# One kernel layer: z split in its own layout and turned by a DMA, the keys multiplied in both halves at once

### Which function is being tuned?

```python
xn = layernorm(x)                                   # without gamma, beta
h = layer_norm(xn) * gamma + beta
keys = h @ Wk.T + bk;  values = h @ Wv.T + bv
kw = exp((keys @ Wka.T + bka) / sqrt(256))
kw = kw / cumsum(kw, axis=1)                        # over the tokens
attn = cumsum(kw * keys, axis=1) * values
xq, xs = mx_quantize(xn)                            # blocks of 32, grid of FP6 E2M3
wq, ws = mx_quantize(wf)
out = x + attn + (xq * xs) @ (wq * ws).T + bf
```

### Which lines change?

z is normalised two tiles ahead in place of one. ScalarE rounds z to f16 in its own layout and GpSimd subtracts; one DMA transpose turns both parts. Only the first two tiles are still turned by TensorE. The multiplies of the keys take both halves in one instruction and write in place. The values' product gets the bank that the turned z had. x has 12 slots, loads are issued ahead of the store of a step, and the statistics run 6 tiles ahead.

```diff
-X_RING = 8
+X_RING = 12
-AHEAD = 5
+AHEAD = 6
...
+            def turn_z(n, k):
...
+                    sp.wait_ge(zlo_done, ready)
+                    wait(sp, val_done, read)
+                    sp.dma_start_transpose(z_turned[:, (k + 1) % Z_RING].rearrange("p a j h t -> p (a j h) t"),
+                                           z_parts[:, (k + 1) % 2].rearrange("p a j d -> p (a j d)")).then_inc(z_in[(k + 1) % Z_RING], 16)
...
+            def step(n, k):
+                turn_z(n, k)
+                turn_d(n, k)
+                load_next(n, k)
+                store(n, k)
...
                 if 2 <= k < B:
...
                     value(0)
-                    turn_z(0)
                     value(1)
-                    turn_z(1)
                     feed(0)
                     feed(1)
...
+                def z_high():
+                    if runs(n, 2):
+                        wait(act, z_done, n + 3)
+                        if k + 2 >= 4:
+                            wait(act, *z_landed(n, k))
+                        copy(z_parts[:, k % 2, 0], z[:, k % 2], zhi_done)
...
-                if k > 2:
+                if k > 1:
                     weight(0)
                     normalise(0)
                     normalise(1)
                     take_keys(0)
+                    d_high()
                     weight(1)
                     log_sum(0)
                     inv_sum(0)
+                    take_keys(1)
+                    log_sum(1)
+                    inv_sum(1)
                     normalise(2)
                     normalise(3)
-                    log_sum(1)
-                    take_keys(1)
-                    inv_sum(1)
-                    z_high(0)
-                    z_high(1)
+                    z_high()
                     guess()
-                    d_high()
...
+                def z_low(off=2):
+                    if runs(n, off):
+                        m, q = n + off, (k + off) % 2
+                        wait(pool, zhi_done, m - 1)
+                        pool.tensor_tensor(z_parts[:, q, 1], z[:, q], z_parts[:, q, 0], ALU.subtract).then_inc(zlo_done, 1)
+
+                def weigh_keys():
                     if runs(n, 0):
...
+                        wait(pool, w_done, 2 * n + 2)
+                        wait(pool, keys_done, 2 * n + 2)
+                        pool.tensor_tensor(keys[:, i], keys[:, i], w[:, i], ALU.mult).then_inc(kw_done, 1)
+
+                def divide():
                     if runs(n, 0):
...
+                        wait(pool, kw_done, n + 1)
+                        wait(pool, inv_done, 2 * n + 2)
+                        pool.tensor_tensor(keys[:, i], keys[:, i], sums[:, i], ALU.mult).then_inc(pin_done, 1)
...
-                quantise()
...
-                weigh_keys(0)
-                divide(0)
-                if k > 2:
-                    dequantise()
-                weigh_keys(1)
-                divide(1)
-                d_low()
+                if k > 1:
+                    quantise()
                     dequantise()
+                    d_low()
+                    weigh_keys()
+                    divide()
+                    z_low()
```

More of the change, by code:

```diff
@@ L159, in build @@
         xd = sb("xd", [P, 2, J, D])
-        z_hi = sb("z_hi", [P, Z_RING, H, S], F16)
-        z_lo = sb("z_lo", [P, Z_RING, H, S], F16)
+        z_parts = sb("z_parts", [P, 2, 2, J, D], F16)
+        z_turned = sb("z_turned", [P, Z_RING, 2, J, H, P], F16)
         d_parts = sb("d_parts", [P, 2, 2, J, D], F16)
@@ L220, in build @@
         zt_done = sem("zt_done")
+        zhi_first = sem("zhi_first")
+        zlo_first = sem("zlo_first")
+        z_in = [sem(f"z_in{k}") for k in range(Z_RING)]
         d_in = [sem(f"d_in{k}") for k in range(2)]
@@ L257, in grouped @@
                 return 2, 4
-            return (0, GROUP) if k > 0 and k % GROUP == 2 else None
+            return (0, GROUP) if k > 0 and k % GROUP == 1 else None
         def groups_before(n, k):
-            return k + 2 if k <= 0 else (n - 2) // GROUP + 3
+            return k + 2 if k <= 0 else (n - 1) // GROUP + 3
         def runs(n, off):
@@ L310, in _ @@
                     sp.dma_start(b_col[:, m, :], src.rearrange("(h p) -> p h", p=P)).then_inc(s_cols, 16)
-            for n in range(1, X_RING):
+            for n in range(1, 8):
                 if n >= UNROLL:
@@ L315, in _ @@
                 load(n, n, n % UNROLL)
+            def turn_z(n, k):
+                if runs(n, 1) and k + 1 >= 2:
+                    ready, read = n, 2 * (n - 3) + 2
+                    if not isinstance(n, int):
+                        for value in (ready, read):
+                            sp.compute_val(value)
+                    sp.wait_ge(s_cols, 16 * 4)
+                    sp.wait_ge(zlo_done, ready)
+                    wait(sp, val_done, read)
+                    sp.dma_start_transpose(z_turned[:, (k + 1) % Z_RING].rearrange("p a j h t -> p (a j h) t"),
+                                           z_parts[:, (k + 1) % 2].rearrange("p a j d -> p (a j d)")).then_inc(z_in[(k + 1) % Z_RING], 16)
             def turn_d(n, k):
@@ new lines, in load_next @@
+            def load_next(n, k):
+                if isinstance(n, int) and (n < 0 or n + X_RING - 3 >= B):
+                    return
+                if k < 3:
+                    for m in ((8,), (9,), (10, 11))[k]:
+                        sp.wait_ge(x_in[m % UNROLL], 16 * (m // UNROLL))
+                        load(m, m, m % UNROLL)
+                    return
+                s = (k - 3) % UNROLL
+                was_stored, was_loaded = 16 * ((n - 3) // UNROLL) + 16, 16 * ((n - 3) // UNROLL) + 48
+                if not isinstance(n, int):
+                    for value in (was_stored, was_loaded):
+                        sp.compute_val(value)
+                sp.wait_ge(stored[s], was_stored)
+                sp.wait_ge(x_in[s], was_loaded)
+                sp.dma_start(xs[:, (n - 3) % X_RING], x[n + X_RING - 3].rearrange("(j p) d -> p j d", p=P)).then_inc(x_in[s], 16)
@@ L412, in turn_tiles, with product @@
                 last.then_inc(done, 1)
-            def product(bank, m, h, hi, lo, done):
+            def product(bank, m, h, turned, done):
                 for f in range(H):
                     rows = slice(h * P, (h + 1) * P)
-                    pe.matmul(bank[:], w_hi[m][:, f, rows], hi[:, f, :], start=(f == 0), stop=False)
-                    pe.matmul(bank[:], w_hi[m][:, f, rows], lo[:, f, :], start=False, stop=False)
-                    last = pe.matmul(bank[:], w_lo[m][:, f, rows], hi[:, f, :], start=False, stop=(f == H - 1))
+                    pe.matmul(bank[:], w_hi[m][:, f, rows], turned[:, 0, :, f], start=(f == 0), stop=False)
+                    pe.matmul(bank[:], w_hi[m][:, f, rows], turned[:, 1, :, f], start=False, stop=False)
+                    last = pe.matmul(bank[:], w_lo[m][:, f, rows], turned[:, 0, :, f], start=False, stop=(f == H - 1))
                 last.then_inc(done, 1)
@@ L442, in turn_z @@
                 def turn_z(f):
[L443 to L449, removed]
+                    if f == 0:
+                        wait(pe, z_done, k + 2)
+                        wait(pe, zlo_first, 2 * (k + 1))
+                    elif k == 0:
+                        wait(pe, w_done, 2)
+                    turn_tiles(T if f == 0 else G[2], [z[:, (k + 1) % 2, j, f * P:(f + 1) * P] for j in range(J)], zt_done)
                 def turn_back(pair):
@@ L463, in score @@
                     if runs(n, 0):
-                        zs = k % Z_RING
                         if h == 0:
-                            wait(pe, zlo_done, 2 * n + 2)
+                            if k < 2:
+                                wait(pe, zlo_first, 2 * k + 2)
+                            else:
+                                wait(pe, *z_landed(n, k))
                             if k == 0:
                                 pe.wait_ge(s_wlo[ATT], 1)
[L470 to L474, removed]
+                        wait(pe, w_done, 2 * (n - 1) + 1 + h)
+                        product(G[2 * h], ATT, h, z_turned[:, k % Z_RING], att_done)
                 def key(h):
                     if runs(n, 0):
-                        zs = k % Z_RING
                         if k == 0:
@@ L483, in key @@
                                 pe.wait_ge(s_wlo[VAL], 1)
-                        if k == 1:
-                            pe.wait_ge(keys_done, 1 + h)
-                        if h == 0:
+                        if h == 0 and k > 1:
                             wait(pe, attn_done, 2 * (n - 2) + 2)
-                        product(G[2 * h + 1], KEY, h, z_hi[:, zs], z_lo[:, zs], key_done)
+                        else:
+                            wait(pe, keys_done, 2 * (n - 1) + 1 + h)
+                        product(G[2 * h + 1], KEY, h, z_turned[:, k % Z_RING], key_done)
                 def value(h):
                     if runs(n, -1):
```

(180 more changed lines are left out.)

195 lines of the change are left out of this document (63 added, 132 removed).

### What does the profiler show before the change?

The page is one execution under the profiler, slowest core; times in us unless marked ns, Lnnn a source line. Parts: engine busy times, 40 slices in busy tenths (PEclk is TensorE's granted clock), DMA queues, the critical chain, the costliest instruction groups (busy, mean ns, idle before and its releaser), DMA issues.

```text
span 459.8 us, 8229 instructions
## 1 busy us (share of the span) xinstructions
PE 424.4 (92%) x2533; PEld 260.7 (57%) x2533; DVE 408.7 (89%) x831; ACT 298.5 (65%) x509; POOL 363.2 (79%) x249
## 2 busy tenths in 40 slices
PE   4785598999999999999999999999999999999985
PEld 2542364566566566666666556666566665666653
DVE  4899999998998999999999999999999998777771
ACT  3364376666677676667677767666767777766630
POOL 3589567898797888888788888898888888888960
PEclk9998799999999999999999999999999999999998
DMA  6902124554344544543444443554355443433323
GB/s 186 306 1 46 29 56 101 138 137 119 112 107 124 137 111 117 137 129 113 123 135 100 130 131 97 137 137 118 110 137 137 110 121 87 61 84 93 87 73 115
DMA packets 102996, 52.03 MB, mean 113 GB/s; under 512 B 68800, under 2 KB 102976, under 8 KB 102976
## 3 DMA queue, kind: packets, MB, share of 16 engines
q1 hardware_dynamic: 102976, 51.79, 42.3%
HBM read 18.22 MB, written 16.78 MB: 76 GB/s over the span
## 4 chain that ended last, share of the span: by engine, by line
DVE 39%; PE 37%; issue 11%; DMA 8%; DVEq 1%; SPq 1%; POOL 1%; ACT 0%; POOLq 0%
PE product L418 9%; PE product L420 8%; PE product L419 8%; DVE w_sum L1021 6%; DVE xs L1041 5%; DVE z_lo L952 5%; DVE zero_bank L1046 4%; DVE bn L962 4%; DVE pooled L1026 4%; DMA xs<-in_L_attn_hidden_states 3%; PE result_bank L458 3%; DMA result<-xs 3%; PE result_bank L438 2%; PE result_bank L436 2%; PE result_bank L437 2%
## 5 line engine op out<-in xcount | busy, mean ns | idle before, releaser
L418 PE MATMUL product<-z_hi,w_hi 128*128 128x512 f16 x384 | 146.9, 383 | 13.6 <-DVE attn L1034 6.7
L419 PE MATMUL product<-z_lo,w_hi 128*128 128x512 f16 x384 | 146.7, 382 | 0.0
L420 PE MATMUL product<-z_hi,w_lo 128*128 128x512 f16 x384 | 146.7, 382 | 0.0
L811 POOL TENSOR_TENSOR pooled_in<-keys_w,w_sum_inv 128x512 f32<-128x512 f32 x64 | 81.5, 1274 | 39.8 <-ACT w_sum_inv L627 34.3
L609 ACT ACTIVATE w<-product,att_bias,att_scale 128x512 f32<-128x512 f32 x64 | 49.7, 777 | 87.1 <-PE product L420 86.4
L800 POOL TENSOR_TENSOR keys_w<-keys,w 128x512 f32<-128x512 f32 x64 | 81.4, 1271 | 16.8 <-ACT keys L615 16.7
L1021 DVE TENSOR_TENSOR_SCAN w_sum<-w,zero_bank 128x512 f32<-128x512 f32 x64 | 77.7, 1214 | 6.9 <-ACT w L609 5.5
L1026 DVE TENSOR_TENSOR_SCAN pooled<-pooled_in,zero_bank 128x512 f32<-128x512 f32 x64 | 75.9, 1188 | 2.0 <-POOL pooled_in L811 2.0
L823 POOL TENSOR_TENSOR d_parts<-xd,d_parts 128x1024 f16<-128x1024 f32 x32 | 68.2, 2130 | 7.8 <-ACT d_parts L576 7.8
L438 PE MATMUL result_bank<-w_lo,d_turned 128*128 128x256 f16 x256 | 71.1, 278 | 0.0
L436 PE MATMUL result_bank<-w_hi,d_turned 128*128 128x256 f16 x256 | 71.1, 278 | 0.0
(11 more groups left out here) (99 smaller groups left out, 598.6 us busy)
## 6 DMA issues: line engine op xcount, KB each, us to landing
xs<-in_L_attn_hidden_states SPq DMA_DIRECT2D x32, 512.0 KB, 3.4
result<-xs SPq DMA_DIRECT2D x31, 512.0 KB, 3.0
d_turned<-d_parts SPq DMA_TRANSPOSE x32, 4.3
result<-xs SPq DMA_DIRECT2D x2, 256.0 KB, 2.2
wka_nat<-in_L_attn_Wka SPq DMA_DIRECT2D x1, 256.0 KB, 2.6
w_nat<-in_L_attn_Wk SPq DMA_DIRECT2D x1, 256.0 KB, 3.0
w_nat<-in_L_ffn_weight SPq DMA_DIRECT2D x1, 256.0 KB, 5.2
w_nat<-in_L_attn_Wv SPq DMA_DIRECT2D x1, 256.0 KB, 5.4
```

The source lines that it names most:

```text
L418: pe.matmul(bank[:], w_hi[m][:, f, rows], hi[:, f, :], start=(f == 0), stop=False)
L419: pe.matmul(bank[:], w_hi[m][:, f, rows], lo[:, f, :], start=False, stop=False)
L420: last = pe.matmul(bank[:], w_lo[m][:, f, rows], hi[:, f, :], start=False, stop=(f == H - 1))
L811: pool.tensor_tensor(pooled_in[:, i, h], keys_w[:, i, h], w_sum_inv[:, i, h], ALU.mult).then_inc(pin_done, 1)
```

### How long did it take before?

| | |
|---|---|
| time of the profiled execution | 461.66 us |
| its span | 459.8 us |
| granted TensorE clock, mean | 0.985 of full speed |
| TensorE, matmul | 424.4 us, 92% |
| VectorE | 408.7 us, 89% |
| GpSimd | 363.2 us, 79% |
| ScalarE | 298.5 us, 65% |
| DMA queue q1 | 51.79 MB, 42.3% of 16 engines |
| ScalarE, mean of one of 128x512 | weight (Exp) 0.777, keys 0.762, Ln of the sum 0.62, Exp of it 0.62 us |

### Did it help?

Run time went up by 10.9%.

With the change the kernel takes 513.35 us (median of 4 runs, 512.9 to 513.7) against 463.25 us before (also 4 runs): a ratio of 1.109 (95% interval 1.105 to 1.112), 50.1 us slower. The profiled execution took 512.9 us, its span is 511.1 us.

The account below looks back on a forecast made before the run. TensorE was taken to bound the kernel before, at 12.9 us a tile; a GpSimd-ScalarE loop would take 14.6. Over some 29 tiles 1.7 us each is 49 us, with the ends about +42: 505 us, range 484 to 518.

Parts of the forecast that it names:

- What bounds the kernel before: Middle of the run: TensorE, busy 286.03 of 290 us, sets the 12.9 us period; without turning matmuls it could go below 12.
- The six operations: GpSimd's work per tile after the change, 1.91 + 1.91 + 2.13 + 2.13 + 2 x 2.35 = 12.8 us, no wait counted.
- The wait for d_hi: GpSimd idles between dequantising and d_lo while ScalarE makes d_hi: 1.05 us plus a hand-over each way, giving about 14.0 us.
- The chain on ScalarE: After d_hi: second weight, Ln, Exp, second keys, about 2.8 us before GpSimd's multiplies; d_lo covers 2.1, giving 14.6 us.
- The two ends: Step 1 carries more GpSimd work, the last two steps less; the total becomes about +42 us, against 49 us over the tiles.
- The way to a faster kernel: Wide multiplies at 1.9 us, ScalarE's part hidden: GpSimd at 12 us, about 445 us; chance of over 0.5% faster 0.06.

### Why it became slower, and how the prediction did

**The main cause.** GpSimd became the engine that sets the period, and it has to stand still in each round. Before, a tile took 12.90 us, set by TensorE, and GpSimd worked for 11.0 us of it. The change put the subtraction for z_lo (2.14 us) on GpSimd and saved 0.37 us there by the wide multiplies, so its work is 12.81 us a tile. The order then puts the subtraction for d_lo right behind the dequantising that ScalarE's d_hi needs, so GpSimd waits for 1.29 us, and again for 0.45 us for the second half of the keys. With some 0.1 us of other hand-overs that makes 14.64 us a tile, and 28 steps of 1.74 us more are 48.7 of the 51.3 us between the spans. Two runs show it from both sides. With the subtraction for z_lo moved between dequantising and d_lo, and nothing taken away (the two DMA turns were issued in the other order too), both gaps went, the period was 12.91 us in the mean and the kernel took 467.8 us in place of 513.35. With that subtraction cut to 32 of 1,024 columns where it was, both gaps stayed, the period fell by 1.83 us to 12.82 us in the mean and the kernel took 462.4 us. Either repair alone comes back to about the time before, so neither the amount of work nor the gaps alone would have cost much; together they do. Both runs keep the rest of the change (12 slots for x, loads ahead of stores, statistics 6 tiles ahead, the turn by DMA), so none of that is the loss.

**What bounds the kernel before: TensorE, at 286 of 290 us.** Right as far as it matters. The prediction held that TensorE, without the turning matmuls, could go below 12 us a tile. The relief was smaller: TensorE was busy for 12.7 us a tile before, for 12.4 us with the change (at a granted clock of 0.97), and for 12.0 us in the two faster kernels (at 1.00). It brought nothing, since GpSimd took longer for a tile than TensorE had before.

**The six operations at 12.8 us.** Right: 12.81 us. The wide multiplies, estimated at 2.35 us, took 2.36.

**The wait for d_hi, about 1.2 us.** Right: 1.29 us in the middle. The figure came from the 1.05 us that ScalarE took for d_hi in the kernel before, where the work on the keys mostly hid it.

**The chain on ScalarE, 2.8 us of which d_lo covers 2.1.** Right in kind and nearly in size: from the end of d_hi to the end of the second keys it took 2.5 us, and the gap was 0.45 us against 0.7 forecast. The forecast period of 14.6 us was met (14.64), and a little luck is in how closely: this gap came out 0.25 us smaller, the wait for d_hi 0.1 us larger, and about 0.1 us of other hand-overs was not counted.

**The two ends.** This is the step that missed. The prediction said that step 1's extra work and the lighter last steps make the total about +42 us, that is 7 us less than 49 from the middle. Measured, the stretch up to the first wide multiply of step 2 grew by 13.0 us and the one after that of step 30 shrank by 10.4 us, so +2.6 in place of -7. No figure stood behind the -7 us, and the start was undersized. Of the 13.0 us, 3.9 are only the place of that multiply in its step, now behind d_lo and both waits (it begins 7.7 us after the step's quantising, against 3.9 before). The other 9.2 us lie ahead of that quantising: by then GpSimd has one quantising, one dequantising, one d_lo and two z_lo more behind it, 10.2 us by their means. So 513.35 us came where 505 was named, in the range of 484 to 518.

**The way to a faster kernel, multiplies at 1.9 us and the waits hidden, 445 us.** It failed on both conditions: 2.36 us, and two waits in every tile.

**DMA and the clock.** DMA traffic rose (67.5 MB against 51.8, 55.3% of the engines against 42.3%), and loads of x landed in 4.3 us in place of 3.4. It did not set the time: the kernel with the subtraction moved carries the same traffic in less time. TensorE's granted clock was 0.97 of full speed in the middle with the change, with TensorE busy for 245 of 290 us, and 1.00 before, with 286 of 290. It came back to 1.00 in both runs whose period fell, with 271 and 272 us. In the step read, TensorE's pace doesn't enter GpSimd's round: both gaps ended with operations that ScalarE ran back to back from the end of the dequantising on. So the lower clock goes with TensorE's idle time and is not the cause of the loss.

**What is left open.** What the kernel would take with neither the gaps nor the extra work on GpSimd was not tried. Giving the subtraction to VectorE as it is does not get there: the kernel took 509.2 us, since a loop through VectorE then held the same 14.7 us; it fell to 13.1 us in the last steps, where VectorE's batch statistics had ended.

### What carries over to other kernels?

Before work goes to an idle engine, add up that engine's operations of one round and compare with the period: 11.0 us of 12.90 left room for 1.9 us here, and 1.8 were used up. Then read the new order for pairs in which engine A makes something, engine B turns it at once, and A needs it next: A's wait is B's time plus two hand-overs in each round (1.06 us and 0.23 us here), unless an independent operation of at least that length stands between them. Here moving one operation to that place, with the order of two DMA issues exchanged, was worth about 45.5 us.

### What did the runs show of the hardware?

- An operation of VectorE with two inputs in SBUF and one of GpSimd held each other up. In the kernel with the subtraction for z_lo given to VectorE, that operation (128x1024) took 1.21 us at the least and 2.71 in the median of 30. In 29 of the 30 it began inside an operation of GpSimd, at different points of it, and ended 1.07 to 1.09 us after that had ended. The wait shows as a longer operation and not as idle time. The other way round, in the same kernel (timeline of VectorE and GpSimd):

```profile
63.76 1.41 DVE L997 TENSOR_TENSOR z_parts<-z,z_parts 128x1024 f16<-128x1024 f32 x1
...
64.04 2.89 POOL L828 TENSOR_TENSOR xd<-q,q_back 128x1024 f32<-128x1024 fp8e4 x1
```

GpSimd's dequantising, 1.91 us elsewhere, took 2.89 us: it had begun inside VectorE's, and ended 1.76 us after that. The scans and the batch statistics on VectorE, with one input in SBUF, kept 1.2 and 0.41 us beside a busy GpSimd. The Trainium skill, page "SBUF — State Buffer", section "SBUF: two separate sides", says that the two share a pair of ports as an exclusive lock for the whole instruction, which a VectorE operation with two SBUF inputs takes against a GpSimd operation that reads SBUF. This trace agrees, with the two delays just given.
- GpSimd's time for two f32 inputs grows by (2.364 - 1.272) us / 512 = 2.13 ns a column, and a doubled width saves only 0.18 us of fixed time. The Trainium skill, page "GPSIMD Engine Reference", section "Elementwise — side-by-side cycle accounting", has about 2.6 cycles an element for two inputs. At the 1.2 GHz that the Trainium skill uses in the same section, that is 2.17 ns by estimate, and the trace agrees with its 2.13 ns.
